# Four PSUM banks instead of two under the query and key projections of an attention stage

**Trace summary.** How to read it: one execution, slowest core, us unless ns; L and a number is a source line. 1 busy time by engine, 2 the same in 40 slices (tenths; PEclk the granted TensorE clock), 3 DMA queues, 4 the chain that set the end, 5 groups by cost and what they waited for, 6 DMA issues and landing times.

```text
span 1553.2 us, 17027 instructions; the slowest of 8 cores (1542.2 to 1553.2 us)
## 1 busy us (share of the span) xinstructions
PE 1123.2 (72%) x6308; PEld 592.6 (38%) x6308; DVE 510.4 (33%) x801; ACT 401.9 (26%) x725; POOL 61.4 (4%) x118
## 2 busy tenths in 40 slices
PE   4333675686776688988886677676777598979793
PEld 0222412324142155655553414223242165646462
DVE  1344171272724710111112272561735602030303
ACT  2000240231423222332321141332414232222221
POOL 0113600000000000000000000000000000000000
PEclk9999956959577689978898857869586698979796
DMA  0566999800000240000025000000004100000001
GB/s 4 96 89 97 153 125 126 251 8 21 1 28 0 78 153 1 1 1 28 1 109 177 27 0 28 0 28 1 0 14 163 54 1 1 1 28 1 28 1 54
DMA packets 22757, 76.76 MB, mean 49 GB/s; under 512 B 3036, under 2 KB 3068, under 8 KB 19478
## 3 DMA queue, kind: packets, MB, share of 16 engines
q0 software_dynamic: 16272, 41.95, 15.2%
q1 hardware_dynamic: 6406, 33.73, 6.4%
HBM read 84.05 MB, written 25.17 MB: 70 GB/s over the span
## 4 chain that ended last, share of the span: by engine, by line
PE 48%; DVE 19%; issue 10%; DMA 8%; ACT 6%; PEldq 6%; PEld 1%; DVEq 0%; SPq 0%; ACTq 0%; POOLq 0%; POOL 0%
PE ps L213 48%; DVE rTbf L741 12%; PEldq L245 6%; DMA stag<-wqkv 3%; DMA xf<-x 2%; DVE kTs L651 1%; DMA out<-vtok 1%; ACT qT L626 1%; PEld ps L213 1%; DVE xT L992 1%; DMA stag<-wout 1%; DVE aoT L757 1%; ACT vtok L678 1%; ACT L1019 1%; DVE xf L850 1%
## 5 line engine op out<-in xcount | busy, mean ns | idle before, releaser
L213 PE MATMUL ps<-xT,w1a 128*128 128x256 bf16 x2048 | 290.8, 292 | 24.2 <-ACT er L1019 24.2
L213 PE MATMUL ps<-rot,hT 128*128 128x512 bf16 x1024 | 264.5, 387 | 17.9 <-DVE stzb L462 17.9
L213 PEld LDWEIGHTS ps<-xT,w1a 128*128 128x128 bf16 x2048 | 213.3, 105 | 113.0 <-issue 32.7
L741 DVE RECIPROCAL rTbf<-ps 1x256 bf16<-1x256 f32 x128 | 210.8, 1700 | 91.2 <-PE ps L213 90.3
L1057 ACT ACTIVATE hT<-ps,b1col 128x256 bf16<-128x256 f32 x256 | 120.9, 474 | 316.7 <-PE ps L213 316.5
L213 PE MATMUL ps<-xT,rot 128*128 128x256 bf16 x1024 | 139.0, 297 | 46.1 <-ACT qT L626 29.8
L213 PEld LDWEIGHTS ps<-rot,hT 128*128 128x128 bf16 x1024 | 101.2, 99 | 94.8 <-issue 23.3
L992 DVE CAST xT<-ps 128x512 bf16<-128x512 f32 x32 | 21.4, 689 | 350.1 <-PE ps L213 343.4
L213 PEld LDWEIGHTS ps<-xT,rot 128*128 128x128 bf16 x1024 | 105.2, 106 | 80.9 <-issue 61.4
L717 ACT ACTIVATE eT<-ps,cconst 128x512 bf16<-128x512 f32 x128 | 87.8, 687 | 88.5 <-PE ps L213 88.4
L213 PE MATMUL ps<-eT,onesbf 128*1 128x256 bf16 x256 | 71.9, 381 | 29.2 <-ACT eT L717 22.4
(11 more groups left out here) (102 smaller groups left out, 666.2 us busy)
## 6 DMA issues: line engine op xcount, KB each, us to landing
rot<-w2img SPq DMA_DIRECT2D x16, 1024.0 KB, 13.5
xf<-x SPq DMA_DIRECT2D x16, 512.0 KB, 3.7
w1a<-w POOLq DMA_DIRECT2D x32, 256.0 KB, 25.5
w2img<-w POOLq DMA_DIRECT2D x32, 256.0 KB, 76.9
rot<-rotimg SPq DMA_DIRECT2D x8, 1024.0 KB, 5.9
stag<-wqkv POOLq DMA_DIRECT2D x24, 256.0 KB, 3.7
out<-qT POOLq DMA_DIRECT2D x8, 512.0 KB, 2.9
out<-vtok POOLq DMA_DIRECT2D x8, 512.0 KB, 2.9
```

The costliest lines, as they stand in the source:

```text
L213: return e.matmul(o, l, r, start=s_, stop=la, skip_group_check=True)
L741: e.reciprocal(rTbf(c0, 256), pk(6 + par, 0, 256, 0, 1)),
```

**Timings so far.**

- time, median of 3 runs: 1554.37 us (1551.55 to 1557.86)
- profiled execution, its own time: 1554.74 us
- span of its slowest core (core 1): 1553.2 us (all cores 1542.2 to 1553.2)
- mean granted TensorE clock, all cores: 0.809 to 0.814
- busy on core 1: PE 1123.2 us (72%), DVE 510.4 us (33%), ACT 401.9 us (26%)
- chain that ended last: PE 48%, DVE 19%, issue 10%, DMA 8%, ACT 6%, PEldq 6%

**Task.**

```python
qkv = x @ Wqkv.T                                  # 2048 x 1024 @ 1024 x 3072
q, k, v = split(qkv)                              # 16 heads of 64, 8 chunks of 256 tokens
lam = sigmoid(relu(log_pos @ Wl1.T + bl1) @ Wl2.T + bl2).T
scores = einsum('bhnqd,bhnkd->bhnqk', qc, kc) * scale * lam
out = einsum('bhnqk,bhnkd->bhnqd', softmax(scores), vc)
x = layernorm(x + out @ Wout.T + bout)
h = gelu(x @ W1[7] + b1[7])
x = layernorm(x + (h @ W2[7] + b2[7]) * softmax(x @ Wr.T)[:, 7:8])
```

**Modification.** The groups of queries and of keys take banks 0, 1, 2, 3 in turn. A query group on bank 0 or 1 waits for that bank's last users (transposes, attention times values, hidden activations of B), one on bank 2 or 3 as before. A key group waits for the evacuation of the query group on its own bank, four groups back. The value groups stay on banks 2 and 3, and wait for key groups 2 and 3 and then for each other's evacuations, two groups back. The later users of the banks name the new last readers. No instruction is added or removed; matmuls, evacuations and their order on each engine stay.

```diff
--- before.py
+++ after.py
@@ -607,7 +607,7 @@
             qev = []
             deps_half = list(rr) + [h_free[0], h_free[1]]
             for pi in range(4):
-                bk = 2 + (pi % 2)
+                bk = pi % 4
                 grp_last = None
                 for sub_j in range(2):
                     jc = pi * 2 + sub_j
@@ -617,8 +617,12 @@
                         first = (cc == 0)
                         deps = ()
                         if first and sub_j == 0:
-                            deps = tuple(deps_half) + (qk_free[pi % 2],
-                                                       hbank_free[2 + pi % 2]) + xT_ready
+                            if bk < 2:
+                                bdep = (tr_free[bk], av_free[bk])
+                            else:
+                                bdep = (qk_free[bk - 2],)
+                            deps = tuple(deps_half) + bdep + \
+                                (hbank_free[bk],) + xT_ready
                         grp_last = mm(pk(bk, sub_j * 256, 256), lhsT, rhs, first, cc == 7,
                                       deps, 1 if (cc == 7 and sub_j == 1) else 0,
                                       new_gen=(first and sub_j == 0))
@@ -627,7 +631,6 @@
                                         AF.Copy, bias=0.0, scale=cconst[:, 1:2]),
                            (grp_last, y2_free[0], t_c18), 1)
                 qev.append(tokev)
-                qk_free[pi % 2] = tokev
 
             kev = []
             lam_copy[0] = VV(lambda e: e.tensor_copy(lam_sb[:, 0:512],
@@ -635,7 +638,7 @@
                              (lam_m[0],), 1)
 
             for pr in range(4):
-                bk = 2 + (pr % 2)
+                bk = pr % 4
                 grp_last = None
                 for sub_j in range(2):
                     jc = 8 + pr * 2 + sub_j
@@ -643,7 +646,7 @@
                         lhsT = sap(rot, [[32768, 128], [1, 128]], offset=cc * 3072 + jc * 128)
                         rhs = sap(xT, [[2048, 128], [1, 256]], offset=cc * 256)
                         first = (cc == 0)
-                        deps = (qk_free[pr % 2],) if (first and sub_j == 0) else ()
+                        deps = (qev[pr],) if (first and sub_j == 0) else ()
                         grp_last = mm(pk(bk, sub_j * 256, 256), lhsT, rhs, first, cc == 7,
                                       deps, 1 if (cc == 7 and sub_j == 1) else 0,
                                       new_gen=(first and sub_j == 0))
@@ -653,7 +656,6 @@
                                        lam_sb[:, 0:512]),
                           (grp_last, lam_copy[pr]), 1)
                 kev.append(tokk)
-                qk_free[pr % 2] = tokk
                 if pr + 1 < 4:
                     nxt = pr + 1
                     lam_copy[nxt] = VV(lambda e, nxt=nxt, bkk=lam_banks[nxt]:
@@ -671,7 +673,9 @@
                 for cc in range(8):
                     lhsT = sap(xT, [[2048, 128], [1, 128]], offset=cc * 256 + s * 128)
                     rhs = sap(rot, [[32768, 128], [1, 512]], offset=cc * 3072 + 2048 + dvh * 512)
-                    deps = (qk_free[g % 2],) if cc == 0 else ()
+                    deps = ()
+                    if cc == 0:
+                        deps = (kev[2 + (g % 2)],) if g < 2 else (vev[g - 2],)
                     grp_last = mm(pk(bk, 0, 512), lhsT, rhs, cc == 0, cc == 7,
                                   deps, 1 if cc == 7 else 0, new_gen=(cc == 0))
                 tokev = SS(lambda e, s=s, dvh=dvh, bk=bk:
@@ -679,7 +683,6 @@
                                   pk(bk, 0, 512)),
                            (grp_last, y2_free[1]), 1)
                 vev.append(tokev)
-                qk_free[g % 2] = tokev
             last_A_qkv_tok = vev[-1]
             xT_free = vev[-1]
 
@@ -746,8 +749,9 @@
 
             def do_bulk(g):
                 bk = 2 + (g % 2)
+                bdep = vev[2 + (g % 2)] if g < 2 else qk_free[g % 2]
                 mm(pk(bk, 0, 512, 0, 64), onesbf[32:33, 0:64], rTbf(0, 512),
-                   True, True, (prev_recip[4 * g + 3], qk_free[g % 2]), 0,
+                   True, True, (prev_recip[4 * g + 3], bdep), 0,
                    new_gen=True)
                 rbtok = mm(pk(bk, 0, 512, 64, 64), onesbf[32:33, 0:64],
                            rTbf(512, 512), True, True, (), 1, new_gen=True)
@@ -768,7 +772,7 @@
                     rhs = bass.AP(eT, slot * 512 + ks * 256, [[2048, 128], [1, 256]])
                     deps = ()
                     if ks == 0:
-                        deps = (prev_exp[h], av_free[par], tr_free[par],
+                        deps = (prev_exp[h], av_free[par], kev[par],
                                 lam_copy[par], lam_copy[2 + par], vev[3],
                                 router_free[par])
                     last = mm(pk(par, 0, 256, 0, 64), lhsT, rhs, ks == 0, ks == 1,
```

**Forecast.** The prediction took a tile's projections as bound by TensorE waiting for its own banks. Removed waits, 29.8 + 16.2 = 46 us, less a few for early tiles, gave about 44 us: 1554 - 44 = 1510 us, range 1502 to 1523.

**Effect.** Change in run time: -3.5%.

| | before | after |
|---|---|---|
| time, median | 1553.78 us (10 runs) | 1498.73 us (9 runs) |
| ratio, 95% interval | | 0.9649 (0.9636 to 0.9661): faster |
| profiled execution, its own time | 1554.74 us | 1497.59 us |
| span of its slowest core | 1553.2 us (core 1) | 1496.0 us (core 5) |
| mean granted TensorE clock, all cores | 0.809 to 0.814 | 0.803 to 0.805 |

What follows compares the result with a forecast made beforehand.

Steps and rivals of the forecast that it cites:

- the six waits of a tile: Query and key projections: four waits on ScalarE (0.93 us each) and two on VectorE (1.01 us each) go, 5.7 us per tile.
- what stays: Value projections: groups stay two banks deep with the same one-group lag, so their 29.4 us of idle stays.
- the price of a wait: Query and key projections: removed idle of 0.93 or 1.01 us per wait, between 1.91 us groups, 46 us over eight tiles.
- The discount for the early tiles: Early tiles beside loaded DMA queues may wait for tokens instead: a few microseconds off 46 us, leaving about 44 us net.
- the late signal: Projections: a group's finish is signalled by the next group's end; only then starts the 0.69 us evacuation, blocking the following group.
- VectorE as a new wait: Key groups: VectorE's multiply and gate copy, about 1.6 us, still fit into 1.91 us, so no new wait.
- The risk named: Projections: denser work lowers the clock, 1.3 us more per group, 58 us slower net, 1612 us; chance of slower 0.02.

**Why the prediction was wrong in its number and right in its mechanism.**

**The main cause.** The kernel became 55.1 us faster, 1553.78 to 1498.73 us, because TensorE no longer stops between the query and key groups of a tile. Summed over eight tiles, the stretch from the first query to the first value matmul fell from 194.0 to 139.4 us in the mean of the cores, by 54.6 us; every other stretch stayed within 0.5 us. The forecast was 1510 us, with 1502 to 1523 us as its range: the direction, the six waits of a tile and what stays were right, and the gain was put at 44 us, which is too small.

**The step that failed: the price of a wait.** The prediction summed the idle column, 29.8 us behind query evacuations and 16.2 us behind key evacuations, 46 us, and took that idle time as the whole price of a wait, with 1.91 us as the length of a group. But 1.91 us is the length of a group whose last matmul nothing follows. In the trace before, one such matmul of 256 columns lasts 273 ns; in a stream the matmuls start 109 ns apart (1.75 us for 16). A wait therefore lays bare the 0.16 us by which the last matmul outlasts its turn, and this time is booked as busy. Group starts 2.84 and 2.92 us apart became 1.75 us: 1.09 us for each of four waits and 1.17 us for each of two, 6.7 us a tile, 53.6 us in all, instead of 5.7 us and 46 us. The remaining 1.0 us is the clock: of this stretch, 31.7 us ran at half clock and not 33.7 us, and a matmul takes twice as long there (starts 212 ns apart instead of 109 ns). The busy time shows the same two parts: with no matmul removed it fell from 139.4 to 130.8 us in the mean of the cores, by 8.7 us, which is 48 x 0.16 = 7.7 us of tails and 1.0 us of clock. Putting the value groups on four banks as well checked this price by itself: its four waits a tile hold 3.66 us of idle, 29 us in all, and the projections fell by 35.1 us, where 34 us had been worked out with the 0.16 us.

The Trainium skill, "TensorE: Matmul & The Clock Gate", section "Step-by-step: what each phase is for", says that the end of one matmul, when its last column runs through the array, overlaps the start of the next, so that a stream pays only for the columns and a lone matmul for its latency as well. The trace agrees, with 109 ns against 273 ns. The page "Perfetto Trace Analysis" of the Trainium skill, section "Tensor Engine Instruction (MATMUL, LD_WEIGHTS)", adds that a matmul's end in the profile is estimated; the distance of the starts, which needs no end, is the safer reading.

**The discount for the early tiles** was a guess, and there was nothing to discount. The forecast took about 2 us off the 46 us for tiles that run beside loaded DMA queues. On core 5, before and after, the stretch from first query to first value matmul shrank by 6.6, 6.5, 6.7 and 6.6 us in the four tiles of the first half and by 5.6, 6.8, 6.8 and 6.7 us in those of the second. The waits lay on TensorE's own chain with ScalarE and VectorE, and the loaded queues took none of the gain.

**Why the waits were there: the late signal and two banks together.** The prediction said that a group's finish is only signalled by the end of the next one, and that the evacuation then blocks the group after. With two banks and a drain behind each query and key group, so that each group is signalled at its own end, the kernel took 1511.83 us against 1556.99 us; with four banks and the same drains 1513.03 us. Four banks are worth 55 us with the late signal; with the prompt one the totals differ by 1.2 us, less than their intervals can tell. The evacuation with both releases takes about 0.93 us, half of a group of 1.75 us, so two banks are enough once it may start in time. The drain itself costs 0.39 us a group, but it also frees the bank in time for the first two value groups. So the stretches of the projections came out close to each other: 220.1 us with four banks alone, 222.9 us with two banks and drains, 220.0 us with both, against 274.8 us before. The traces of the kernels with drains are longer in all mainly by their output projections (98.2 and 99.7 us against 91.8 us), in which the clock was at 0.50 for 53.5 and 56.7 us instead of 39.5 us.

**VectorE as a new wait.** The prediction said that VectorE's work for a key group, multiply and gate copy, takes about 1.6 us, fits into the 1.91 us of a group and makes no new wait. The group shrank to 1.75 us, and VectorE still had 0.26 us of idle in it: right, with less room than was thought.

**What stays.** The value groups' idle time was to stay at 29.4 us, and is 29.4 us.

**The clock.** The risk named was that denser work lowers the clock in the projections (1612 us). It did not: in the tile shown the clock stood at 0.50 and 0.76 in the first 8 us of the eight groups and at 1.00 in the rest, and over the whole stretch less time passed at half clock than before. The lower mean clock of the kernel after, 0.803 to 0.805 against 0.809 to 0.814, went with no slower matmul in the densest stage: those of the feed-forward block took 292 and 387 ns in the mean before and after. The stretch at full clock got shorter, and the attention steps, mostly at half clock, did not. The clock did move time elsewhere in the experiments. The output projection, untouched in all of them, took 92.3 us before and 91.8 us after, but 100.6 us when only the queries had four banks and 104.0 us when the values had them too. The clock was at 0.50 in it for 40.5, 39.5, 58.7 and 66.1 us, in this order; half of each difference is the difference in length, to within about 1 us. With only the queries on four banks the kernel gained 10.6 us, although its projections gained 20.3 us. What fixes the moment at which the clock rises in that stage was not tested and stays open.

**What to carry to other kernels.**

Price a stall of TensorE by the distance between starts, stalled and in a stream, and not by the idle column: the last matmul's own tail (here 0.16 us a wait) hides in its busy time, and with many short groups this was a seventh of the gain (48 x 0.16 = 7.7 of 54 us). When a bank is handed back late, look first at when the group before is signalled. Where it comes one group late, more banks and a prompt signal each cure it: here the projections came out within 3 us of each other (220.0 to 222.9 us). A drain costs 0.39 us a group, more banks add no instruction, and with the values on four banks too the projections fell to 185.0 us, the shortest here. When several cores run the same program, do not judge a change of 1% by the total alone; lay the stages beside each other, for an untouched stage can move by as much through the clock.

**What the runs showed of the hardware.**

- A drain behind a group of 16 matmuls costs 0.39 us at 2.4 GHz (starts 2.14 us apart instead of 1.75 us) when TensorE would otherwise stream on.
- The same output projection takes from 10.4 to 15.2 us, by when the clock rises from 0.50 (1.2 GHz) to 1.00 (2.4 GHz) within it. In one run it stayed at 0.50 from 1198 to 1210 us with TensorE busy 3.87 to 4.00 us of each 4 us, and in another it stood at 0.97 in the window from 1212 to 1216 us, though the stage had begun only at 1208.8 us.
